# A weight sum over 32 adapters: two accumulators throughout, x kept in place, and the store of blocks 0 to 3 put between the loads of block 6

### What is the reference?

```python
# scale, wscale, bscale, zp: (32,)   wq: (32, 1024, 1024) int32   bq: (32, 1024) int32
dW = einsum('i,ijk->jk', scale * wscale, wq.astype(f32)) + dot(scale, zp.astype(f32))
W  = weight + dW
db = einsum('i,ij->j', scale * bscale, bq.astype(f32)) + dot(scale, zp.astype(f32))
b  = bias + db
out = x + einsum('bsi,oi->bso', x, W) + b
```

### What does the change do?

The program is written anew in these points. All blocks use two accumulators: even adapters add into W, odd ones into `odd`, which is added to W at the end of a block or half block. Blocks 6 and 7 are both cut into two halves of 512 columns. The ring has six slots instead of eight, and in their place all of x lies in `xy` (64 KB in each partition), whose space the results take over; the four x loads no longer wait. The small first loads are issued by ScalarE's queue, not by SyncE's, so that the first tile leads SyncE's queue. All loops are unrolled. Blocks 0 to 3 are stored in one transfer of 4 MB between the two halves of block 6's loads, blocks 4 and 5 behind the last load, and blocks 6 and 7 together, bank by bank, at the end; ScalarE makes all copies of results.

```diff
-RING = 8
+RING = 6
...
-    TAIL = 2
-    MAIN = NB - TAIL
-    EARLY = 2
+    MAIN = NB - 2
+    EARLY = NB // 2
...
-    TAIL_CUTS = [
-        [(0, IN // 2, 4), (IN // 2, IN // 2, 4)],
-        [(0, IN // 2, 4), (IN // 2, 3 * IN // 8, 4), (7 * IN // 8, IN // 8, 8)],
-    ]
+    whole = [(0, IN, i0, 2) for i0 in range(0, N, 2)]
+    halved = [(h * HALF, HALF, i0, 4) for h in range(HALVES) for i0 in range(0, N, 4)]
+    tiles = [(b, *t) for b in range(NB) for t in (whole if b < MAIN else halved)]
...
+            x_every = 4
+            for j in range(len(tiles)):
+                if tiles[j][:2] == (MAIN, HALF) and tiles[j][3] == 0:
+                    sp.wait_ge(y_ready, EARLY * Q)
+                    store(0, TT, 0, EARLY * P, early_stored)
+                load_tile(j)
+                n, left = divmod(j, x_every)
+                if left == 0 and n < TT // X_TILE:
+                    sp.dma_start(xy[:, n * X_TILE:(n + 1) * X_TILE, :], x_rows[:, n * X_TILE:(n + 1) * X_TILE, :]
+                                 ).then_inc(x_loaded[n], 16)
+
+            sp.wait_ge(y_ready, MAIN * Q)
+            store(0, TT, EARLY * P, MAIN * P, early_stored)
             for q in range(Q):
-                sp.wait_ge(banks_free, Q + (NB - 1) * Q + q + 1)
-                sp.dma_start(out_rows[:, q * QT:(q + 1) * QT, (NB - 1) * P:], y_bank(q, (NB - 1) % MAIN)
-                             ).then_inc(late_stored, 16)
-            sp.wait_ge(early_stored, 16)
-            sp.wait_ge(late_stored, 16 * (2 + Q))
+                sp.wait_ge(y_ready, (NB - 1) * Q + q + 1)
+                store(q * QT, (q + 1) * QT, MAIN * P, OUT, late_stored)
...
+                for i in range(i0, i0 + ni):
+                    ints = tile_view(j)[:, i - i0, :]
+
+
+                    dve.wait_ge(summed, step - 1 if i else step)
+                    if i == 1:
+                        nc.vector.tensor_scalar(odd[:, 0:kc], ints, coef[:, i:i + 1], None,
+                                                ALU.mult).then_inc(summed, 1)
+                    else:
+                        add_to = odd[:, 0:kc] if i % 2 else part
                         nc.vector.scalar_tensor_tensor(
...
+                            out=add_to, in0=ints, scalar=coef[:, i:i + 1], in1=add_to,
+                            op0=ALU.mult, op1=ALU.add).then_inc(summed, 1)
+                    step += 1
+                if i0 + ni == N:
+                    dve.wait_ge(summed, step)
+                    nc.vector.tensor_tensor(part, part, odd[:, 0:kc], ALU.add).then_inc(summed, 1)
+                    step += 1
...
+            for b in range(NB):
+                turn_weights(b, 0)
+                if b < MAIN:
+                    turn_weights(b, 1)
+                    multiply(b, 0, 0)
+                    multiply(b, 0, 1)
+                    for q in range(1, Q):
+                        multiply(b, q, 0)
+                        multiply(b, q, 1)
+                        turn_back(b, q - 1)
+                else:
                     for q in range(Q):
...
+                        multiply(b, q, 0)
+                    turn_weights(b, 1)
+                    multiply(b, 0, 1)
+                    for q in range(1, Q):
+                        multiply(b, q, 1)
+                        turn_back(b, q - 1)
+                turn_back(b, Q - 1)
```

More of the change, by code:

```diff
@@ L32 @@
 BANK = 512
-RING = 8
+RING = 6
 X_TILE = 4
-def cut(chunks, adapters):
-    return [(k0, kc, i0, ni) for k0, kc, ni in chunks for i0 in range(0, adapters, ni)]
+HALVES = 2
 def cond_linear_residual(nc: bass.Bass, x, scale, wq, wscale, bq, bscale, zp, weight, bias, out):
@@ L49, in cond_linear_residual @@
     NB = OUT // P
-    TAIL = 2
-    MAIN = NB - TAIL
-    EARLY = 2
-    assert MAIN % 2 == 0 and TAIL == 2 and Q == 4 and N % 32 == 0 and TAIL <= EARLY
-    SLOT = 2 * IN
-    MAIN_CUT = [(0, IN, SLOT // IN)]
-    TAIL_CUTS = [
-        [(0, IN // 2, 4), (IN // 2, IN // 2, 4)],
-        [(0, IN // 2, 4), (IN // 2, 3 * IN // 8, 4), (7 * IN // 8, IN // 8, 8)],
-    ]
[L62 to L77, removed]
+    HALF = IN // HALVES
+    HK = KT // HALVES
+    MAIN = NB - 2
+    EARLY = NB // 2
+    assert N % 4 == 0 and Q == 4 and KT == 8 and IN == OUT
+    SLOT = 2 * IN
+    whole = [(0, IN, i0, 2) for i0 in range(0, N, 2)]
+    halved = [(h * HALF, HALF, i0, 4) for h in range(HALVES) for i0 in range(0, N, 4)]
+    tiles = [(b, *t) for b in range(NB) for t in (whole if b < MAIN else halved)]
+    consumed, w_done, block_start = [], {}, []
+    step = 0
+    for b, k0, kc, i0, ni in tiles:
+        if k0 == 0 and i0 == 0:
+            block_start.append(step)
+            step += 1
+        step += ni
+        consumed.append(step)
+        if i0 + ni == N:
+            step += 1
+            w_done[b, k0 // HALF if kc == HALF else HALVES - 1] = step
+            if kc == IN:
+                w_done[b, 0] = step
     x_rows = x.rearrange("b s k -> (b s) k").rearrange("(p t) k -> p t k", t=TT)
@@ L93, in cond_linear_residual @@
         W = sb("W", [P, 2, IN])
-        odd = sb("odd", [P, IN // 2])
+        odd = sb("odd", [P, IN])
         WT = sb("WT", [P, KT, P])
         yT = sb("yT", [P, 2, BANK])
-        y = sb("y", [P, TT, MAIN, P])
+        xy = sb("xy", [P, TT, IN])
         ident = sb("ident", [P, P])
@@ L116, in cond_linear_residual @@
         tile_loaded = [sem(f"tile_loaded{s}") for s in range(RING)]
-        x_loaded = sem("x_loaded")
+        x_loaded = [sem(f"x_loaded{n}") for n in range(TT // X_TILE)]
         weight_loaded = [sem(f"weight_loaded{s}") for s in range(2)]
@@ L126, in cond_linear_residual @@
         b_done = sem("b_done")
-        b_now_ready = sem("b_now_ready")
+        b_taken = sem("b_taken")
         x_turned = sem("x_turned")
@@ L135, in cond_linear_residual @@
         y_turned = sem("y_turned")
-        banks_free = sem("banks_free")
+        y_ready = sem("y_ready")
         early_stored = sem("early_stored")
@@ L141, in cond_linear_residual @@
         block = ctx.enter_context(nc.Block())
[L144 to L152, removed]
+        b_rows = WT[0:N + 1, :, :].rearrange("n k p -> n (k p)")
@@ L154, in as_bank, with results, tile_view @@
+        bq_rows = yT[0:N, :, :].rearrange("n a c -> n (a c)").bitcast(I32)
+        def results(q, b):
+            return xy[:, q * QT:(q + 1) * QT, b * P:(b + 1) * P]
         def as_bank(q):
             return acc[:, q, :].rearrange("p (t o) -> p t o", o=P)
[L157 to L163, removed]
+        def tile_view(j):
+            _, _, kc, _, ni = tiles[j]
+            return ring[:, j % RING, 0:ni * kc].rearrange("p (i k) -> p i k", i=ni)
@@ L165, in _ @@
         @block.sync
         def _(sp):
[L167 to L185, removed]
-                if j >= RING:
[L187 to L228, removed]
@@ L230, in _, with load_tile @@
-            store(EARLY, MAIN, late_stored)
-            store(MAIN, NB - 1, late_stored)
-            for q in range(Q):
-                sp.wait_ge(banks_free, Q + (NB - 1) * Q + q + 1)
-                sp.dma_start(out_rows[:, q * QT:(q + 1) * QT, (NB - 1) * P:], y_bank(q, (NB - 1) % MAIN)
-                             ).then_inc(late_stored, 16)
-            sp.wait_ge(early_stored, 16)
-            sp.wait_ge(late_stored, 16 * (2 + Q))
+            def load_tile(j):
+                b, k0, kc, i0, ni = tiles[j]
+                if j >= RING:
+                    sp.wait_ge(summed, consumed[j - RING])
+                sp.dma_start(tile_view(j), wq[i0:i0 + ni, b * P:(b + 1) * P, k0:k0 + kc].rearrange("i p k -> p i k")
+                             ).then_inc(tile_loaded[j % RING], 16)
@@ new lines, in store @@
+            def store(tok0, tok1, o0, o1, stored):
+                sp.dma_start(out_rows[:, tok0:tok1, o0:o1], xy[:, tok0:tok1, o0:o1]).then_inc(stored, 16)
+            x_every = 4
[8 more added lines that the diff above has]
+                                 ).then_inc(x_loaded[n], 16)
@@ L239, in _ @@
+            sp.wait_ge(y_ready, MAIN * Q)
+            store(0, TT, EARLY * P, MAIN * P, early_stored)
+            for q in range(Q):
+                sp.wait_ge(y_ready, (NB - 1) * Q + q + 1)
+                store(q * QT, (q + 1) * QT, MAIN * P, OUT, late_stored)
+            sp.wait_ge(early_stored, 2 * 16)
+            sp.wait_ge(late_stored, 16 * Q)
         @block.gpsimd
@@ L261, in _ @@
             dve.wait_ge(ident_ready, 1)
[L263 to L274, removed]
-                        nc.vector.scalar_tensor_tensor(
-                            out=part, in0=tile_view(s, kc, ni)[:, i, :], scalar=coef[:, i0 + i:i0 + i + 1],
-                            in1=part, op0=ALU.mult, op1=ALU.add).then_inc(summed, 1)
-                        step += 1
@@ L316, in _ @@
-            for n in range(TAIL):
-                sum_tail_block(n)
-            dve.wait_ge(early_stored, 16)
-            for q in range(Q):
-                dve.wait_ge(y_turned, (NB - 1) * Q + q + 1)
```

(145 more changed lines are left out.)

39 lines of the change are left out of this document (3 added, 36 removed).

### What did one profiled run look like?

One profiled execution on the slowest core, in us unless ns is written; L12 is line 12 of the kernel. 1 busy time (PEld: TensorE's weight loads), 2 busy tenths in 40 slices (PEclk: granted clock), 3 DMA queues, 4 the chain that ended last, 5 costly groups with the idle time before them and its releaser, 6 DMA issues.

```text
span 418.5 us, 2999 instructions
## 1 busy us (share of the span) xinstructions
PE 299.6 (72%) x848; PEld 154.4 (37%) x848; DVE 345.6 (83%) x375; ACT 64.0 (15%) x97; POOL 0.7 (0%) x6
## 2 busy tenths in 40 slices
PE   0351451699849984997399929992999855969594
PEld 0351451544424432443244424441444422434242
DVE  0766846789999999999999999995686889897942
ACT  0130330401210121012101210121011200220002
POOL 0000000000000000000000000000000000000000
PEclk9997666889968995999589968996799995989899
DMA  4999999999999999999999999999999999999798
GB/s 161 390 406 418 426 400 418 410 409 409 409 409 410 409 410 408 410 410 409 411 408 410 410 409 411 409 408 347 352 318 318 340 327 379 332 279 265 161 352 280
DMA packets 57835, 155.49 MB, mean 372 GB/s; under 512 B 3009, under 2 KB 17345, under 8 KB 57314
## 3 DMA queue, kind: packets, MB, share of 16 engines
q1 hardware_dynamic: 56962, 152.24, 97.1%
q10 hardware_dynamic: 864, 3.15, 2.0%
HBM read 146.99 MB, written 8.39 MB: 371 GB/s over the span
## 4 chain that ended last, share of the span: by engine, by line
DVE 50%; DMA 34%; PE 8%; issue 3%; SPq 2%; ACT 1%; DVEq 0%
DVE W L275 46%; DMA ring<-_itok_Bx4096x_dram 26%; DMA y<-in_x_dram 8%; PE turn L340 4%; PE acc L366 4%; DVE W L307 2%; DVE odd L307 1%; SPq L169 1%; PE acc L349 0%; DVE W L313 0%; DVE W L267 0%; SPq L190 0%; ACT xT L392 0%; ACT WT L401 0%; SPq L191 0%
## 5 line engine op out<-in xcount | busy, mean ns | idle before, releaser
L275 DVE SCALAR_TENSOR_TENSOR W<-ring,coef,W 128x1024 f32<-128x1024 int32 x192 | 246.7, 1285 | 23.5 <-DMA ring<-_itok_Bx4096x_dram 16.8
L366 PE MATMUL acc<-xT,WT 128*128 128x512 f32 x512 | 244.8, 636 | 14.6 <-ACT WT L401 14.6
L366 PEld LDWEIGHTS acc<-xT,WT 128*128 128x128 f32 x512 | 102.6, 205 | 140.0 <-issue 134.8
L307 DVE SCALAR_TENSOR_TENSOR W<-ring,coef,W 128x512 f32<-128x512 int32 (+2 forms) x80 | 51.2, 641 | 21.8 <-DMA ring<-_itok_Bx4096x_dram 21.3
L410 ACT ACTIVATE yT<-acc,b_now 128x512 f32<-128x512 f32 x32 | 22.0, 687 | 184.8 <-PE acc L366 184.7
L340 PE MATMUL turn<-ident,y 128*128 128x128 f32 x128 | 24.1, 373 | 36.3 <-DMA y<-in_x_dram 36.1
L307 DVE SCALAR_TENSOR_TENSOR odd<-ring,coef,odd 128x512 f32<-128x512 int32 (+2 forms) x75 | 47.9, 639 | 0.0
L358 PE MATMUL turn<-ident,W 128*128 128x128 f32 x64 | 14.1, 382 | 46.1 <-DVE W L275 30.6
L340 PEld LDWEIGHTS turn<-ident,y 128*128 128x128 f32 x128 | 22.8, 202 | 37.4 <-DMA y<-in_x_dram 29.1
L358 PEld LDWEIGHTS turn<-ident,W 128*128 128x128 f32 x64 | 10.8, 197 | 49.7 <-DVE W L275 33.4
L401 ACT ACTIVATE WT<-turn,zp_sum 128x1024 f32<-128x1024 f32 (+3 forms) x11 | 9.7, 882 | 99.7 <-PE turn L358 99.7
(11 more groups left out here) (15 smaller groups left out, 9.5 us busy)
## 6 DMA issues: line engine op xcount, KB each, us to landing
ring<-_itok_Bx4096x_dram SPq DMA_DIRECT2D x120, 1024.0 KB, 17.1
y<-in_x_dram SPq DMA_DIRECT2D x4, 2048.0 KB, 9.8
ring<-_itok_Bx4096x_dram SPq DMA_DIRECT2D x8, 768.0 KB, 15.9
out_dram<-y SPq DMA_DIRECT2D x1, 4096.0 KB, 19.5
W<-in_L_cond_weight_dram ACTq DMA_DIRECT2D x6, 512.0 KB, 6.9
out_dram<-y SPq DMA_DIRECT2D x1, 2048.0 KB, 21.1
ring<-_itok_Bx4096x_dram SPq DMA_DIRECT2D x4, 512.0 KB, 12.1
W<-in_L_cond_weight_dram SPq DMA_DIRECT2D x2, 512.0 KB, 8.9
```

The costliest lines, as they stand in the source:

```text
L275: nc.vector.scalar_tensor_tensor(out=part, in0=tile_view(s, kc, ni)[:, i, :], scalar=coef[:, i0 + i:i0 + i + 1], in1=part, op0=ALU.mult, o ...
L307: nc.vector.scalar_tensor_tensor(out=add_to, in0=ints, scalar=coef[:, i:i + 1], in1=add_to, op0=ALU.mult, op1=ALU.add).then_inc(summed, 1)
L366: mm = nc.tensor.matmul(acc[:, q, :], WT[:, k, :], xT[:, k, q * BANK:(q + 1) * BANK], start=(k == 0), stop=(k == KT - 1))
```

### What were the times without the change?

| what | value |
|---|---|
| median of three runs | 417.49 us |
| profiled execution, its span | 418.5 us |
| TensorE busy | 299.6 us (72%) |
| VectorE busy | 345.6 us (83%) |
| ScalarE busy | 64.0 us (15%) |
| bytes moved | 155.49 MB, mean 372 GB/s |
| first 10 us of the span | 150 GB/s |
| 128x1024 accumulation (line 275) | 192 times, mean 1285 ns |
| 128x512 and narrower accumulations (line 307) | 155 times, mean 640 ns |
| chain of work that ended last | VectorE 50%, DMA 34%, TensorE 8% |

### Faster or slower?

The edit cost 1.3% of the run time.

The changed kernel takes 423.31 us (median of four runs, 422.21 to 424.36) against 417.29 us for the kernel before beside it; the ratio is 1.0128 with a 95% interval of 1.0093 to 1.0164. The profiled execution took 422.61 us, with a span of 420.8.

A forecast was written before the change was run, and what follows sets the result against it. The prediction took the transfers to bound the loads: blocks 0 to 5 until 279 us, 109 us for 37.8 MB to near 388, then 29 us of end, 417 in all, less about 1. Likeliest 416 us, range 408 to 424.

The forecast's parts named there:

- VectorE's second accumulator frees VectorE: Blocks 0 to 5: two accumulators free VectorE, loads stay at about 411 GB/s, phase ends at about 279 us instead of 282.
- From 279 us on, 37.8 MB of 2 KB rows and store at 345 GB/s: Blocks 6 and 7: 33.6 MB of loads plus a 4.2 MB store take 109 us; last load lands near 388 us.
- the store's 12 us in this sum: Among the last two blocks' loads: the 4.2 MB store, counted within 37.8 MB at about 345 GB/s, 109 us.
- 29 us behind the last load: End of kernel: closing adds, weight turns and copies, 32 matmul records, last bank and its store take 29 us.
- This end is longer than before: Behind the last load: half a block is left instead of an eighth, so the end is longer, 29 us.
- 417 us in all, less about 1 us: Whole kernel: sum of 417 us, less about 1 us that the profiled execution is above the median; likeliest 416 us.
- The other side: Strongest way to the other side: 2 KB rows and store at 325 GB/s, clock losses at the end, 424 us.
- the bytes ahead of the last load: From about 279 us to the last load: 37.8 MB, made of 33.6 MB loads and a 4.2 MB store.
- the step from span to time: Final step of the sum: about 1 us taken off 417 us because the profiled execution is above the median.
- Two rivals: Experiments' rivals: shallower ring is part of the loss, 419 to 421 us; store dear among 2 KB rows, 417 or less.

### Why the kernel became slower, and why the prediction had it faster

**The main cause is the 4 MB store that stands between the loads of block 6.** With that store moved behind the last load, and nothing else changed, the kernel takes 410.4 us, 12.9 us less than the changed one and 2% less than the kernel before; with it left out altogether, 411.0. The transfer engines run without a gap (DMA share 1.02) until the last load lands, so bytes ahead of it delay it by their full time: VectorE waits 10.2 us in one piece behind the store, and the chain leaves the loads at 392.0 us instead of 379.6. Behind the last load 28.8 us of turning, multiplying and storing remain, with the transfer engines idle for most of it (share 0.30 from 400 us on), and there the same 4 MB cost nothing that was seen.

**Against the kernel before, it is the 2 MB more that count.** The kernel before stores early too, but only 2 MB. With the early store cut to those 2 MB the changed kernel takes 0.9988 of the time of before (0.9970 to 1.0007), and 4.65 us less than with 4 MB. So the rest of the change, the second accumulator included, gains nothing that can be told from the noise once both kernels store the same amount early; the 2% that the kernel with no early store is ahead come with those bytes out of the way. Whether the kernel before would gain as much with its own 2 MB behind the last load was not run.

Step by step:

- *VectorE's second accumulator frees VectorE, but the transfers go on at about 411 GB/s, so blocks 0 to 5 end only some 3 us earlier.* Right. The rate from 200 to 270 us is 409 GB/s in both, VectorE starts block 6 at 286.1 us instead of 288.6 and 289.1 in the two profiles of before, and with one accumulator put back in blocks 0 to 5 the time is the same (424.55 against 424.24 us).
- *From 279 us on, 37.8 MB of 2 KB rows and store at 345 GB/s, so the last load lands at 388 us.* The mechanism and the rate were right, the bytes were short: the loads leave the chain at 392.0 us, 4 us late. Without the store that follows, 38.9 MB moved in these 113 us, at 344 GB/s. Of the 1.1 MB that were not counted, 0.5 MB are the rows of `weight` for block 7, and the rest were nearly all left of blocks 0 to 5 at 279 us; at that rate they are 3 us, and most of what is left is rounding in the sum (279 and 109.4 are 388.4). The prediction had the store's 12 us in this sum, but did not ask what the time would be without it.
- *29 us behind the last load.* Right: 28.8 us.
- *This end is longer than before, because half a block is left instead of an eighth.* Wrong as a cost. The eighth is what the kernel before has left behind the load that comes last (its last tile is reached at 399.25 of 416.0 us), but that load is not on the chain. There the chain leaves the loads at 386.65 us, with a chunk of 384 columns, and 29.3 us follow, since TensorE needs 12.03 us for that chunk's product and the last eighth waits for TensorE. With the cut into 512, 384 and 128 columns put back the changed kernel takes 421.5 us, 1.8 us less.
- *417 us in all, less about 1 us that the profiled execution is above the median.* This step turned the sign. The first profile of before, a span of 418.5 us, was a long one; a second had a span of 416.0 and took 417.76 us, so a run takes 1.8 us more than its span, not 1 us less. A span of 417 us should have been read as 418.8 us, slower than the 417.3 of before; with the 4 us of the late last load that gives 422.8, and 423.3 was measured.
- *The other side: 2 KB rows and store at 325 GB/s, with clock losses at the end, 424 us.* Near in time, but not by its rate, which was 353 GB/s from 285 to 390 us. The clock loss is there: after the pause the first 16 matmul records take 9.5 us, against 7.1 in the kernel in which TensorE came to them without one.

So two steps failed, the bytes ahead of the last load (4 us) and the step from span to time (2.8 us, with the wrong sign); together they are nearly all of the 7.3 us between 416 and 423.3.

Two rivals are set aside: seven ring slots instead of six bring no gain that can be told (424.1 us), and with the store among the 4 KB rows of block 5 the kernel takes 421.1 us, so that the place changes 3 to 4.5 us of its price, not the bulk. Part of that shows as slower loads behind the store (342 GB/s from 318 to 372 us against 353); why they are slower is open.

### What carries over to other kernels?

While transfers bind, a store put ahead of the last load delays the end by its full time, however early its data is ready (here 12.9 us for 4 MB); if work remains behind the last load that leaves the transfer engines idle, that is the place for it. Cut the rows of a load only where the earlier start on a part is on the chain: block 6 in whole rows, with the stores behind the last load, made 402.7 us of 423.3. And before a sum is set against a time, take the offset between span and time from a run that has both, and read the chain of both kernels from the same point, the last load that is on it.

### What did the runs show of the hardware?

- Row length sets the rate of the loads: tiles with 4 KB rows move at 409 or 410 GB/s (200 to 270 us), those with 2 KB rows at 342 to 354 GB/s (320 to 360 us, in four kernels), with the DMA share at 1.02 or more in both. With block 6 loaded in whole rows the window from 285 to 320 us moved 411 GB/s, with halved rows 370; the 4 MB store in that window has 2 KB rows too and did not bring the 411 down.
- TensorE's clock at the end costs over 2 us. From 396.5 to 399 us, after 5 us without a matmul, the granted clock is 0.50, the lower level of 1.2 GHz, and 16 matmul records take 9.74 us; where TensorE had been busy until then (block 6 in whole rows, 390 to 397 us) the clock is 1.00, the higher level of 2.4 GHz, and they take 7.13. The Trainium skill (TensorE: Matmul & The Clock Gate, "Part 1: The HAM clock gate") has the same two levels, 1.2 GHz for the idle and 2.4 GHz for the busy engine, and these rows agree. Filling the pause with turns until 2.6 us before the last weights are turned kept only part of it (8.80 us).
- A ring with fewer slots had shorter landings at the same rate: 16.9 us with eight, 13.1 with six, 409 GB/s in both (200 to 270 us).
